# The end of the last retention unit and two LayerNorm units are placed inside the second feed-forward stage

**Profile.** How to read it: one execution, slowest core, us unless ns; L and a number is a source line. 1 busy time by engine, 2 the same in 40 slices (tenths; PEclk the granted TensorE clock), 3 DMA queues, 4 the chain that set the end, 5 groups by cost and what they waited for, 6 DMA issues and landing times. The chain is left out here.

```text
span 524.3 us, 8276 instructions
## 1 busy us (share of the span) xinstructions
PE 420.7 (80%) x3008; PEld 253.6 (48%) x3008; DVE 302.6 (58%) x702; ACT 236.3 (45%) x476; POOL 61.6 (12%) x83
## 2 busy tenths in 40 slices
PE   0748789999999999999964589549999797658991
PEld 0446555657576666676423233335555464442340
DVE  7247455676667676767251455676556636432747
ACT  1210355564666556556670266584333211104654
POOL 9400000500000000000000000003360110100000
PEclk9965599999999999999986699958999968768997
DMA  6379446446875588551121300000000000003002
GB/s 195 105 237 322 129 127 198 124 109 195 198 230 124 149 216 232 143 151 49 44 87 43 82 1 1 1 1 0 1 0 1 1 1 1 1 0 83 0 1 81
DMA packets 37305, 48.00 MB, mean 92 GB/s; under 512 B 5072, under 2 KB 26192, under 8 KB 36688
## 3 DMA queue, kind: packets, MB, share of 16 engines
q1 hardware_dynamic: 37264, 47.47, 32.2%
HBM read 26.75 MB, written 19.14 MB: 88 GB/s over the span
## 5 line engine op out<-in xcount | busy, mean ns | idle before, releaser
L523 DVE TENSOR_REDUCE a_mx<-a_work 128x2 f32<-128x512 f32 (+1 forms) x192 | 124.6, 688 | 55.1 <-PE a_work L717 55.1
L602 ACT ACTIVATE a_probs<-a_st 128x512 f32<-128x512 f32 x192 | 103.5, 599 | 35.5 <-PE a_st L634 23.2
L717 PE MATMUL a_work<-a_kst,a_qbd 128*128 128x256 f32 (+1 forms) x512 | 99.1, 312 | 9.7 <-DMA a_qbd<-scratch_parts 9.7
L717 PEld LDWEIGHTS a_work<-a_kst,a_qbd 128*128 128x128 f32 x512 | 85.0, 211 | 35.0 <-issue 19.3
L634 PE MATMUL a_st<-a_qbd,a_kst 128*128 128x512 f32 x128 | 51.2, 419 | 2.1 <-ACT a_probs L602 2.1
L654 PE MATMUL a_pv<-a_probs,a_vx 128*32 128x256 f32 x512 | 40.9, 391 | 0.4 <-ACT a_probs L602 0.4
L1290 DVE TENSOR_TENSOR r_masked<-r_s,const 128x1024 f32<-128x1024 f32 x16 | 19.4, 1215 | 19.8 <-PE r_s L1422 19.8
L638 PE MATMUL a_st<-a_qbd,a_kst 128*128 128x512 f32 x64 | 29.3, 482 | 1.6 <-ACT a_probs L602 0.9
L484 POOL TENSOR_TENSOR a_o_nrm<-a_o_val,a_o_rec 128x512 f32<-128x512 f32 x8 | 10.2, 1275 | 170.5 <-DMA a_o_rec<-scratch_r 82.1
L634 PEld LDWEIGHTS a_st<-a_qbd,a_kst 128*128 128x128 f32 x128 | 23.0, 188 | 8.4 <-ACT a_probs L602 6.0
L156 PE MATMUL a_work<-const,ln_xn 128*128 128x128 f32 x32 | 7.8, 390 | 23.6 <-DVE ln_xn L142 23.6
(11 more groups left out here) (161 smaller groups left out, 659.7 us busy)
## 6 DMA issues: line engine op xcount, KB each, us to landing
a_kst<-scratch_parts SPq DMA_DIRECT2D x16, 512.0 KB, 4.5
a_qbd<-scratch_parts SPq DMA_DIRECT2D x64, 128.0 KB, 4.8
scratch_parts<-a_khi SPq DMA_DIRECT2D x16, 256.0 KB, 3.1
scratch_parts<-a_qhi SPq DMA_DIRECT2D x16, 256.0 KB, 3.6
scratch_o<-a_o_raw SPq DMA_DIRECT2D x8, 512.0 KB, 2.8
scratch_parts<-a_klo SPq DMA_DIRECT2D x8, 256.0 KB, 3.0
scratch_parts<-a_qlo SPq DMA_DIRECT2D x8, 256.0 KB, 3.8
a_o_rec<-scratch_r SPq DMA_DIRECT2D x8, 256.0 KB, 3.3
```

The costliest lines, as they stand in the source:

```text
L523: nc.vector.tensor_reduce(mx[:, AJ * qt + j:AJ * qt + j + heads, g], bank[:, :].rearrange("p (h k) -> p h k", h=heads), AX_X, ALU.max).the ...
L602: nc.scalar.activation(probs[n % 4][:, 512 * half:512 * (half + 1)], st[m % 3][:, :], ACT.Exp, scale=A_SCALE).then_inc(probs_ready, 1)
L717: ins = pe.matmul(bank[:, width * i:width * (i + 1)], q[:, g, j + i, at:at + P], k[:, g, own], start=True, stop=True)
```

**Timings so far.**

- median of the runs: 529.17 us
- the profiled execution: its time, its span: 526.11 us, 524.3 us
- PE, DVE, ACT, POOL busy: 80%, 58%, 45%, 12%
- 450 to 460 us: PE busy, granted clock: 4.82 us of 10, 0.79
- 460 to 470 us: PE busy, granted clock: 4.63 us of 10, 0.67
- 470 to 480 us: PE busy, granted clock: 7.72 us of 10, 0.69
- 480 to 485 us: PE busy, granted clock: 4.08 us of 5, 1.00
- spread (L1471, PE) of the last unit: 2.08 us
- gating (L1305, DVE), two operations: 1.29 us
- transposes of a unit (L156, PE), at 441.30 and 456.32 us: 0.63 us and 1.09 us
- layer 2 of a pair (L1039, PE), at 475.48 and 483.97 us: 1.72 us and 1.16 us
- output layer of a pair (L1054, PE): 1.13 us
- GELU of a 128x512 tile (L958, ACT): 0.68 us
- two tanh of 128x512 (L990, ACT): 1.27 us
- small net, from its first matmul (478.18 us) to the end of its tanh (482.29 us): 4.11 us

**Task.**

```python
x = x + attention(layernorm(x))
x = x + coupled_ffn(layernorm(x))
x = x + retention(layernorm(x))
x = x + coupled_ffn(layernorm(x))
```

```python
g = retention_out.reshape(B * T, H, dv)
normed = ((g - mu) / sqrt(var + GN_EPS)).reshape(B, T, V)
gated = silu(hidden @ w_g + b_g) * normed
proj = gated @ w_p + b_p
...
global_context = x.mean(axis=1, keepdims=True)
gf = _global_net(global_context, ...)        # gelu, gelu, sigmoid
out = x
for _ in range(3):
    tf = _coupling_net(out, ...)             # gelu, gelu, gelu, sigmoid
    combined = 0.7 * gf + 0.3 * tf
    coupling = 0.1 + adaptive_range * (combined - 0.5) * 2.0
    out = out + coupling * _twist(out)
return out
```

**Patch.** The last unit's spread, gating, projection and addition, and the LayerNorm work of units 2 and 3 (deviation, normalising, transposition), leave retention and stand in the event list of stage `f1`, among the first events of pair 0. Retention keeps the variance and the deviation of the last unit. The buffers that both stages need are held over both. In `f1` the sum over the sequences, its small net and the load of `xp` are made for each pair apart. Stage `f0` keeps its order. The diff, cut to its core:

```diff
@@ -760,10 +760,22 @@
...
+    if late:
+        ev = [("r_rec",), ("r_dev", 2), ("a", 0), ("a", 1), ("g1", 0, 0), ("r_swish",), ("r_norm", 2), ("g1", 1, 0), ("r_spread",),
+              ("r_turn", 2), ("r_gated",), ("l2", 0, 0), ("ctx", 0), ("r_proj",), ("g2", 0, 0), *globs(0, 0), ("l3", 0, 0), ("a", 2),
+              *globs(0, 1), ("g1", 2, 0), ("g3", 0, 0), ("z", 0, 0), *globs(0, 2), ("r_stats",), ("r_dev", 3), ("r_norm", 3),
+              ("tanh", 0, 0), ("tanh", 1, 0), ("r_turn", 3), ("a", 3), ("g1", 3, 0), ("zc", 0, 0), ("c", 0, 0), ("ctx", 1), ("c", 1, 0),
+              ("zcopy", 0, 0), *globs(1, 0), ("l2", 1, 0), *globs(1, 1, 2)]
+        done = {e for e in ev}
+        ev += [e for e in slot(1, 0, 0, 0) if e not in done]
+    else:
+        ev = [("a", 0), ("a", 1), ("g1", 0, 0), ("g1", 1, 0), ("ctx", 0), ("l2", 0, 0), ("a", 2), *globs(0, 0),
+              ("g2", 0, 0), ("l3", 0, 0), *globs(0, 1), ("a", 3), *globs(0, 2), ("g3", 0, 0), ("g1", 2, 0),
+              ("z", 0, 0), ("g1", 3, 0)] + slot(1, 0, 0, 0)
+    ev += [("twist",)] + slot(0, 1, 1, 0)
+    for n in range(1, CYCLES - 1):
+        ev += slot(1, n, 0, n) + slot(0, n + 1, 1, n)
     last = CYCLES - 1
     ev += [("zcopy", 0, last), ("l2", 1, last), ("tcol", 0), ("poly", 0), ("g2", 1, last), ("l3", 1, last), ("alpha", 0),
            ("beta", 0), ("g3", 1, last), ("zc", 1, last), ("alpha", 1), ("add", 0), ("beta", 1), ("zcopy", 1, last), ("tcol", 1),
@@ -853,9 +875,12 @@
         @block.sync
         def _(sp):
-            for half in range(2):
-                sp.dma_start(xp[64 * half:64 * half + 64, :], ln.xt[64 - 64 * half:128 - 64 * half, :]
-                             ).then_inc(xp_loaded, 16)
+            for i in range(PAIRS):
+                sp.wait_ge(ln.xt_ready, 2 * i + 2)
+                cols = slice(span * i, span * (i + 1))
+                for half in range(2):
...
-            sp.wait_ge(xp_loaded, 32)
+            for i in range(PAIRS):
+                sp.wait_ge(xp_loaded[i], 32)
+        if late is not None:
+            @block.gpsimd
+            def _(pool):
+                for hg in range(2):
+                    nc.gpsimd.tensor_tensor(late["gated"][hg][:, :], late["o"][hg][:, :], late["gate"][:, hg, :], ALU.mult
+                                            ).then_inc(r_swish_ready, 1)
         @block.vector
...
                 if e[0] == "ctx":
-                    nc.vector.tensor_reduce(ctx_sum[:, :], ln.xt[:, :].rearrange("p (b t) -> p b t", b=BATCH), AX_X, ALU.add
+                    i = e[1]
+                    dve.wait_ge(ln.xt_ready, UNITS // parts * (i + 1))
+                    nc.vector.tensor_reduce(ctx_sum[:, per * i:per * (i + 1)],
+                                            ln.xt[:, SEQ * per * i:SEQ * per * (i + 1)].rearrange("p (b t) -> p b t", b=per), AX_X, ALU.add
                                             ).then_inc(ctx_ready, 1)
+                elif e[0] == "r_norm":
+                    ln.normalise_on_vector(dve, chain, e[1])
+                elif e[0] == "r_gated":
+                    dve.wait_ge(r_spread_mm, 1)
+                    for hg in range(2):
+                        dve.wait_ge(r_swish_ready, hg + 1)
+                        TT(late["gated"][hg][:, :], spread_bank[hg][:, :], late["gated"][hg][:, :], ALU.mult).then_inc(r_gated_ready, 1)
+                elif e[0] == "r_stats":
+                    dve.wait_ge(r_proj_mm, 1)
+                    TT(x_last, pa[3][:, :], x_last, ALU.add).then_inc(r_x_done, 1)
+                    dve.wait_ge(r_x_done, 1)
+                    ln.statistics(chain, UNITS - 1)
                 elif e[0] == "twist":
+                    dve.wait_ge(ln.xn_ready, TILES)
                     for block_out, (block_in, by) in enumerate([(2, 1.0), (3, -1.0), (0, -1.0), (1, 1.0)]):
                         ins = TS(txn[:, :, 32 * block_out:32 * block_out + 32],
                                  ln.xn[:, :, 32 * block_in:32 * block_in + 32], by, None, ALU.mult)
                     ins.then_inc(txn_ready, 1)
-                elif e == ("c", 0, 0):
+                elif e in [("c", 2 * i, 0) for i in range(parts)]:
+                    i = e[1] // 2
+                    own = slice(per * i, per * (i + 1))
                     dve.wait_ge(small_ready, 1)
-                    dve.wait_ge(glob_act, 3)
-                    TS(k0[:, :], tg[:, :], k7[:, 0:1], 0.1, ALU.mult, ALU.add).then_inc(k0_ready, 1)
-                    dve.wait_ge(k0_ready, 1)
+                    dve.wait_ge(glob_act, 3 * i + 3)
+                    TS(k0[:, own], tg[:, own], k7[:, 0:1], 0.1, ALU.mult, ALU.add).then_inc(k0_ready, 1)
+                    dve.wait_ge(k0_ready, i + 1)
                 if e[0] == "c":
                     _, t, n = e
                     dve.wait_ge(t_ready, done[("tanh", t, n)])
@@ -900,7 +953,7 @@
                     TT(u_sb[n][t][:, :], c_sb[t][:, :], moved, ALU.mult).then_inc(u_ready, 1)
                 elif e[0] == "q":
@@ -954,10 +1007,13 @@
         @block.scalar
         def _(act):
             act.wait_ge(mem["rest_loaded"], 32)
-            act.wait_ge(small_ready, 1)
             gelu = lambda dst, src, bias, scale=1.0: nc.scalar.activation(dst, src, ACT.Gelu, bias=bias, scale=scale)
             for e in events:
-                if e[0] == "g1":
+                if e[0] == "r_dev":
+                    ln.deviation(act, e[1])
+                elif e[0] == "r_turn":
+                    ln.copy(act, e[1])
+                elif e[0] == "g1":
                     _, t, n = e
                     if n == 0:
                         act.wait_ge(a_mm, t + 1)
@@ -974,16 +1030,19 @@
                     half = slice(64 * i, 64 * i + 64)
                     gelu(g3[half, :], p3[i][half, :], wcol("b3")[half]).then_inc(g3_ready, 1)
                 elif e[0] == "glob":
-                    act.wait_ge(glob_mm, e[1] + 1)
-                    if e[1] == 0:
-                        gelu(gh1[:, :], pg[0:64, 0:BATCH], wcol("gb1")[0:64], 1.0 / SEQ).then_inc(glob_act, 1)
-                    elif e[1] == 1:
-                        gelu(gh2[:, :], pg[0:32, BATCH:2 * BATCH], wcol("gb2")[0:32]).then_inc(glob_act, 1)
+                    _, i, n = e
+                    own, at = slice(per * i, per * (i + 1)), slice(BATCH * n + per * i, BATCH * n + per * (i + 1))
+                    act.wait_ge(glob_mm, done[e])
+                    if n == 0:
+                        gelu(gh1[:, own], pg[0:64, at], wcol("gb1")[0:64], 1.0 / SEQ).then_inc(glob_act, 1)
+                    elif n == 1:
+                        gelu(gh2[:, own], pg[0:32, at], wcol("gb2")[0:32]).then_inc(glob_act, 1)
                     else:
-                        nc.scalar.activation(tg[:, :], pg[:, 2 * BATCH:3 * BATCH], ACT.Tanh, bias=hg3[:, 0:1],
-                                             scale=0.5).then_inc(glob_act, 1)
+                        act.wait_ge(small_ready, 1)
+                        nc.scalar.activation(tg[:, own], pg[:, at], ACT.Tanh, bias=hg3[:, 0:1], scale=0.5).then_inc(glob_act, 1)
                 elif e[0] == "tanh":
                     _, t, n = e
+                    act.wait_ge(small_ready, 1)
                     act.wait_ge(z_mm, done[("z", t // 2, n)])
                     if n > 0:
                         act.wait_ge(u_ready, done[("c", t, n - 1)])
@@ -1014,22 +1073,48 @@
             for e in events:
                 if e[0] == "a":
                     t = e[1]
+                    pe.wait_ge(ln.xt_ready, t + 1)
+                    if late is not None and t == 2:
+                        pe.wait_ge(r_gated_ready, 1)
+                    if late is not None and t == 3:
+                        pe.wait_ge(r_x_done, 1)
                     pe.matmul(pa[t][:, :], wcol("c1"), ln.xt[:, UT * t:UT * (t + 1)], start=True, stop=True
                               ).then_inc(a_mm, 1)
                 elif e[0] == "glob":
-                    if e[1] == 0:
-                        pe.wait_ge(ctx_ready, 1)
-                        pe.matmul(pg[0:64, 0:BATCH], wcol("g1"), ctx_sum[:, :], start=True, stop=True
...
                     else:
-                        pe.wait_ge(glob_act, 2)
-                        pe.matmul(pg[:, 2 * BATCH:3 * BATCH], wcol("g3r")[0:32], gh2[:, :], start=True, stop=True
-                                  ).then_inc(glob_mm, 1)
+                        pe.wait_ge(glob_act, done[("glob", i, 1)])
+                        pe.matmul(pg[:, at], wcol("g3r")[0:32], gh2[:, own], start=True, stop=True).then_inc(glob_mm, 1)
+                elif e[0] == "r_spread":
+                    pe.wait_ge(r_rec_ready, 1)
+                    pe.wait_ge(ln.xt_ready, 2)
+                    for b in range(2):
+                        for hg in range(2):
+                            own = slice(64 * hg, 64 * hg + 64)
+                            at = CONST["spread"][0] + P * (2 * hg + b)
```

(107 more changed lines are left out.)

**Predicted.** TensorE bounds the whole span, but retention's end is a serial chain: 33.1 us there becomes 25 us at full or 30 us at half clock. Taking 3 to 8 us off, about 5, gives 524.0 us, range 520.5 to 527.5.

**After the run.** The edit saved 0.95% of the run time.

| | before | after |
|---|---|---|
| median, first comparison | 529.02 us (4 executions) | 523.57 us (4) |
| ratio with its 95% interval | | 0.9905 [0.9879, 0.9931] |
| median, second comparison, made with the last two experiments | 527.05 us (13) | 524.19 us (10) |
| ratio with its 95% interval | | 0.9948 [0.9928, 0.9968] |
| the profiled execution: its time, its span | 526.11 us, 524.3 us | 523.99 us, 522.2 us |

The kernel is faster, by 5.5 us in one comparison and 2.9 us in the other. The two profiled executions differ by 2.1 us in span, and the traces explain that part and no more. The profiled execution of the kernel before (526.11 us) was faster than each of the four executions it was timed by (527.68 to 529.39 us). Executions of one and the same kernel lie 4 us and more apart here, so one span is no measure of a change of this size.

The account below looks back on a forecast made before the run.

Parts of the forecast that it names:

- The sum up to the third layer of pair 1: From the end of what stays in retention to that layer: 25 to 30 us after the change, against 33.1.
- The slots behind it: Work behind the third layer of pair 1 was claimed not to move relative to it.
- the way to the other side: Half clock carried into slots at 1.00: 3 us gained, some 4 lost, 530.5 us; chance of slower 0.07.
- The denser start: First layers interleaved with the moved work: would keep TensorE at about half clock and carry it into later slots.
- Two more table loads: ScalarE, for unit 3's root between GELU and tanh: two more loads of 1.28 us, with 0.3 for the root.

Follow-up runs that it names:

- the last two experiments: The changed kernel run again unaltered, 524.19 us; and the changed kernel with discarded matmuls in TensorE's idle stretches and unit 3's root made an identity, 518.60 us.

**Why the prediction was right, and where its steps were off.**

The main cause: the end of retention was a serial chain in which TensorE idled, and the change lays it beside the first layers of the feed-forward stage. With the moved work put back into serial order inside the new stage the kernel took 532.05 us (1.0096 of the kernel before) instead of 523.57 us (0.9905), and the stretch that holds the change, from the end of what stays in retention to the output layer of pair 1 (units 2 and 3; unit 3 is the last one), took 39.85 us instead of 33.63 us. The kernel before took 36.05 us for it.

- **Forecast: faster, 524.0 us, range 520.5 to 527.5 us, about 5 us off.** Measured 523.57 us, and 524.19 us in a second comparison. The direction and the range were right. That the time came within 0.5 us is in part luck: the gain was 5.5 us from the median of 4 executions of the kernel before (529.02 us), but 2.9 us in the comparison with 13 and 10 executions, and 2.4 us of the stretch in the traces.
- **The sum up to the third layer of pair 1, from where both orders are alike: 25 us at full clock, 30 us at half clock, against 33.1 us.** From the end of what stays in retention to that layer it took 28.9 us (453.51 to 482.41 us), and with matmuls of discarded results in TensorE's idle stretches, which kept the clock up, 24.3 us (455.52 to 479.83 us). The totals hold, the terms in part. The sum charged half clock to the early steps alone: 14.0 to 19.4 us up to the end of the first small net, 10.1 us behind it, waits apart. Measured were 16.0 and 12.9 us (with those matmuls 14.6 and 9.7 us). The projection ran at 2.17 us (forecast 2.05 to 3.75 us), and the half clock stood behind it: unit 3's first layer took 2.08 us (forecast 1.1 us), and the second small net 3.6 us (forecast 2.8 us), with layer 2 at half clock between its first two matmuls. The eight small matmuls behind unit 3's first layer, 1.87 us, had no term. So the total came out between its two ends because one error made up for the other.
- **The slots behind it should not move.** This step failed. The third layer and the accumulation behind it ran at half clock, 1.97 and 2.90 us instead of 1.07 and 1.98 us, so of the 4.2 us gained at the third layer 2.4 us were left at the next output layer. The prediction had named this as the way to the other side, with some 4 us lost; 1.8 us were. From that output layer on nothing moved (34.90 and 35.06 us).
- **The denser start as what could keep the clock low.** The prediction named it as the reason for which TensorE might stay at about half clock. From 469 us on it is the other way round: the clock was low for want of work. Matmuls with discarded results in the idle stretches, that is, an even denser start, took the kernel to 519.31 us, and the granted clock of the stretch in its trace from 0.70 to 1.00.
- **Two more table loads, 2.6 us on the path.** There were three, ahead of the root, of tanh and of GELU again, and they were worth less than forecast: with the clock held up, leaving them all out took 1.8 us off. The chain through the root, unit 3's normalising and its transposes runs beside the load of tanh's table and the tanh; in the changed kernel both ended together (473.68 and 473.74 us). The load ahead of GELU ended before its input was there. At the clock as it was, leaving all three out gave 1.3 us up to the accumulation, of which 0.8 us were lost to the half clock again, and no gain showed in the time (526.38 us against 523.57 and 524.19 us).
- **The sums for each pair apart** had no term of their own in the prediction beyond the second small net. With one sum for all sequences the kernel took 524.51 us, so nothing that can be measured hangs on the split.

Why so large a move brings so little: the first tanh of pair 0 (units 0 and 1) comes 11.6 us sooner, but unit 3 comes out of its LayerNorm last of all, and everything of pair 1 has to follow it. From that tanh to the third layer of pair 1 it was 2.39 us before and is 9.94 us now. The serial part was not removed; it was shifted onto pair 1, with pair 0's work beside it.

What stays open: why the first comparison showed 5.5 us and the second 2.9 us. The stretch was 33.63 and 33.88 us in the two traces of the changed kernel. Of the 2.6 us between the comparisons 2.0 us are in the kernel before (529.02 and 527.05 us), whose 27 later executions ranged from 525.5 to 530.05 us. They go largely with the mean granted clock: the fastest, 525.5 us, had 0.888, the two slowest, 529.87 and 530.05 us, 0.875. And the part of the kernel ahead of the stretch, the same in all kernels with the change, ended between 451.94 and 456.48 us in their seven traces. So the spread lies, in these traces, largely outside what was changed; why an execution gets more or less of the full clock there is open.

**What to carry to other kernels.**

When a serial tail is laid beside the next stage's head, follow the piece that comes last in the tail: what depends on it is the new critical path, and its length is the bound on the gain. Where TensorE runs in short bursts behind waits, price each of its steps at both clock levels, and look whether idle time can be filled with anything at all; here matmuls that nobody reads brought 4 to 5 us by the medians, as much as the change itself, in three of four executions. A function of another table in the middle of a GELU and tanh sequence cost three loads here, but only those loads count on which the last arriving data wait: 1.8 of 3.8 us.

**What the runs showed of the hardware.**

- Work whose results are thrown away made the kernel faster (519.31 us against 523.57 and 524.19 us), since the clock stayed at 2.4 GHz in that stretch instead of falling to 1.2 GHz at 460 us and again from about 469 to 486 us.
- The half clock outlasts the idle time that brought it: after 3.3 us of idle TensorE it lasted until 486 us, though TensorE was busy for 2.00 of 2 us in each window from 476 to 480 us. In the same kernel it stood at 0.50 from 442 to 448 us, with TensorE fully busy, behind 3.2 us of idle time.
- GELU and tanh share a table when GELU comes first (one load at 473.44 us before, none at the later changes between them), but tanh behind a root came with a table behind which GELU needed a load of its own, so that one root cost three loads (469.56, 471.17 and 474.32 us).
